# Attention and expert layers on one core: key tiles of 128 instead of 96, and products of a constant in front of five waits

### What is the reference?

```
x = x + cross attention 0(layernorm(x), context)   16 heads of 8, with pad mask and a 512 x 154 mask
x = x + block(layernorm(x))                        causal self attention, 16 heads of 8, then 4 gated experts
x = x + cross attention 1(layernorm(x), context)   16 query heads, 4 key heads, no mask, then an output product
x = x + experts(layernorm(x))                      8 gated experts of 64 hidden units and a shared one
```

### What does the change do?

1. `KT` becomes 128. The two key tiles are then keys 0 to 127 and 26 to 153, and `OVER` becomes 102. Everything sized by KT follows: weights of T products 128 columns wide, identity of the mask product 128 x 128, exponentials on 128 partitions, value products 128 rows deep. The number of instructions stays the same, and so do the 512 columns streamed.
2. A new helper `stream` issues products of the identity and a constant (`ones_b`, 512 columns, bf16) into a bank that the job behind them overwrites. They stand in front of five waits: 6 before the first S job of item 0, 34 before that of item 8, 6 before that of item 16, 6 before the first T job's wait for `max_rows` in item 0 and 12 in item 10. Ahead of them only the waits that make the bank free are taken.
3. The wait for the stacked keys of cross attention 0 moves from before the slots to behind the first of these streams; in its old place stands a wait for `ones_b`. In `t_job` the wait for `probs` comes ahead of that for `max_rows`.

```diff
-KT = 96
+KT = 128
 CT = (0, SC - KT)
 OVER = 2 * KT - SC
+STREAM_S = {0: 6, ITEMS: 34, 2 * ITEMS: 6}
+STREAM_T = {0: 6, ITEMS + 2: 12}
...
+            def stream(n, bk):
+
+                for _ in range(n):
+                    mm(bank(bk), ident_b[:, :], ones_b[:, :], start=True, stop=True)
...
             def s_job(N, hh, k):
                 layer, b, g = place(N)
                 h = 4 * g + hh
+                sj = s_index(N, hh, k)
+                bk = S_BANKS[sj % 3]
+                if hh == k == 0 and N in STREAM_S:
+                    if sj >= 3:
+                        pe.wait_ge(s_max, sj - 2)
+                    stream(STREAM_S[N], bk)
                 if g == hh == k == 0:
                     wait_stacked(pe, q_split(layer, b))
+                    if layer == CROSS0:
+                        wait_stacked(pe, SP_K0)
...
             def t_job(N, hh, k):
                 layer, b, g = place(N)
                 h = 4 * g + hh
-                if hh == k == 0:
-                    pe.wait_ge(max_rows[N % 2], 16 * (N // 2 + 1))
-                    if N == 0:
-                        pe.wait_ge(stack_fill, 16 * 4)
-                        pe.wait_ge(maskt_ready, B)
                 j, rows, q0, _ = t_jobs(layer)[k]
                 tj = t_index(N, hh, k)
                 bk = T_BANKS[tj % 2]
                 if tj >= 2:
                     pe.wait_ge(probs, tj - 1)
+                if hh == k == 0:
+                    if N == 0:
+                        pe.wait_ge(maskt_ready, B)
+                    if N in STREAM_T:
+                        stream(STREAM_T[N], bk)
+                    pe.wait_ge(max_rows[N % 2], 16 * (N // 2 + 1))
+                    if N == 0:
+                        pe.wait_ge(stack_fill, 16 * 4)
...
-            wait_stacked(pe, SP_K0)
+            pe.wait_ge(ones_ready, 1)
```

More of the change, by code:

```diff
@@ L893, in s_job @@
                 ts, w = s_jobs(layer)[k]
-                sj = s_index(N, hh, k)
-                bk = S_BANKS[sj % 3]
                 if S_BANKS[sj % 3] == CTX_BANK and sj < 3:
```

### What did one profiled run look like?

One profiled execution on the slowest core, in us unless ns is written; L12 is line 12 of the kernel. 1 busy time (PEld: TensorE's weight loads), 2 busy tenths in 40 slices (PEclk: granted clock), 3 DMA queues, 4 the chain that ended last, 5 costly groups with the idle time before them and its releaser, 6 DMA issues.

```text
span 444.6 us, 6131 instructions
## 1 busy us (share of the span) xinstructions
PE 376.3 (85%) x2244; PEld 195.2 (44%) x2244; DVE 227.4 (51%) x708; ACT 217.6 (49%) x447; POOL 22.4 (5%) x42
## 2 busy tenths in 40 slices
PE   4678999979817978799979879989769999989796
PEld 1454545533303543354544334644733334533474
DVE  5584345662407678377666022271675444562552
ACT  3413346666701585366564637265136545476531
POOL 2112000000300003000010000001001000000000
PEclk9855579998975799699988998999965555699979
DMA  6537000000440016000000000002104000000000
GB/s 206 150 106 269 7 1 4 1 3 1 101 113 0 1 34 157 28 3 3 1 3 3 2 0 0 1 0 73 35 2 107 6 1 1 2 2 1 0 25 24
DMA packets 15447, 16.44 MB, mean 37 GB/s; under 512 B 3661, under 2 KB 13810, under 8 KB 15418
## 3 DMA queue, kind: packets, MB, share of 16 engines
q1 hardware_dynamic: 11986, 12.30, 9.3%
q0 software_dynamic: 2208, 3.46, 3.2%
q10 hardware_dynamic: 1224, 0.30, 0.3%
HBM read 4.78 MB, written 0.52 MB: 12 GB/s over the span
## 4 chain that ended last, share of the span: by engine, by line
PE 61%; ACT 12%; DVE 10%; DMA 8%; SPq 4%; issue 3%; ACTq 2%
PE PS L962 12%; PE PS L939 12%; PE PS L908 8%; ACT PR L666 3%; SPq L401 3%; PE PS L941 3%; DVE nmax L1256 3%; DMA QA<-parts 3%; PE PS L972 3%; PE PS L1088 3%; DMA QA<-nrows 2%; PE PS L1160 2%; PE PS L869 2%; PE PS L1106 2%; PE PS L910 2%
## 5 line engine op out<-in xcount | busy, mean ns | idle before, releaser
L1256 DVE TENSOR_REDUCE nmax<-PS 128x2 f32<-128x308 f32 (+4 forms) x256 | 115.0, 479 | 102.4 <-PE PS L912 41.2
L666 ACT ACTIVATE PR<-PS 96x512 f32<-96x512 f32 (+4 forms) x256 | 123.2, 513 | 76.9 <-PE PS L943 33.7
L908 PE MATMUL PS<-KS,QA 72*128 72x154 bf16 (+4 forms) x256 | 71.7, 309 | 17.4 <-DMA KS<-parts 9.6
L939 PE MATMUL PS<-QA,KS 75*128 75x512 bf16 (+1 forms) x192 | 68.4, 361 | 14.4 <-ACT PR L666 6.8
L908 PEld LDWEIGHTS PS<-KS,QA 72*128 72x128 bf16 x256 | 28.7, 113 | 56.6 <-issue 27.8
L962 PE MATMUL PS<-PR,V 96*9 96x512 f32 x256 | 43.0, 751 | 0.6 <-ACT PR L666 0.6
L939 PEld LDWEIGHTS PS<-QA,KS 75*128 75x128 bf16 (+1 forms) x192 | 22.1, 115 | 34.3 <-ACT PR L666 18.4
L939 PE MATMUL PS<-QA,K 75*96 75x512 bf16 x64 | 35.3, 563 | 1.2 <-ACT PR L666 1.0
L912 PE MATMUL PS<-causal_b,ident_b 128*128 128x128 bf16 x128 | 31.0, 243 | 0.0
L656 ACT ACTIVATE O<-PS 128x512 f32<-128x512 f32 x24 | 14.2, 593 | 30.8 <-PE PS L962 30.7
L910 PE MATMUL PS<-msk,ident_b 128*128 128x154 bf16 x128 | 29.0, 276 | 0.0
(11 more groups left out here) (162 smaller groups left out, 479.1 us busy)
## 6 DMA issues: line engine op xcount, KB each, us to landing
QA<-parts SPq DMA_DIRECT2D x36, 128.0 KB
wl<-in_late SPq DMA_DIRECT2D x4, 665.5 KB, 6.1
QA<-parts POOLq DMA_DIRECT2D x18, 128.0 KB, 4.6
KS<-parts SPq DMA_DIRECT2D x12, 128.0 KB
KS<-parts POOLq DMA_DIRECT2D x6, 128.0 KB, 6.2
cst<-in_consts SPq DMA_DIRECT2D x1, 552.0 KB, 5.4
X<-in_x SPq DMA_DIRECT2D x2, 256.0 KB, 4.5
out_x<-X SPq DMA_DIRECT2D x2, 256.0 KB, 2.3
```

The source lines that it names most:

```text
L666: nc.scalar.activation(PRv[0:rows, N % 2, hh, at:at + S - q0], bank(T_BANKS[tj % 2], rows, S - q0, q0), ACT.Exp).then_inc(probs, 1)
L908: last = mm(bank(bk, P, w, w * i), q, keys, start=True, stop=layer == CROSS1)
L939: last = mm(bank(bk, rows, S - q0, q0), keys, QAv[0:TOP, b, h, q0:S], start=True, stop=layer == CROSS1)
L1256: nc.vector.tensor_reduce(nmax[:, N % 2, at:at + len(ts)], PS[:, S_BANKS[sj % 3], 0:w * len(ts)].rearrange("p (t k) -> p t k", k=w), AX.X, ...
```

### How fast was the old version?

| | us |
|---|---|
| median of 2 runs (446.98 to 447.2) | 447.09 |
| the profiled execution's own time | 446.59 |
| its span | 444.6 |
| TensorE busy, share of the span | 376.3, 85% |
| VectorE, ScalarE, GpSimd busy | 227.4, 217.6, 22.4 |

### What happened to the run time?

New time over old: 0.951, so faster.

| | before | changed |
|---|---|---|
| median, us | 447.86 (10 runs) | 427.58 (11 runs, 421.86 to 431.31) |
| profiled execution, its span | 446.59, 444.6 | 425.72, 423.7 |
| mean granted clock | 0.827 | 0.907 |

The ratio of the changed kernel to the one before is 0.951, 95% interval 0.947 to 0.955: faster by about 5%. The ratios in this document leave out disturbed executions (over 1.5% above the shortest of their kernel); the medians hold them, and the profiled executions of e7 and e9 are such ones. 417.6 was forecast with 408 to 433; profiled against profiled it was 29.5 us of gain forecast and 20.9 measured.

The account below looks back on a forecast made before the run. TensorE was taken as the bound, held at its lower clock in both cross attentions by 96-key products. Terms of -8.5, -16.8, -2.1 and -2.1 sum to -29.5 us, giving a median of 417.6, range 408 to 433.

Parts of the forecast that it names:

- main case: Whole kernel: wider tiles and streams raise TensorE's clock, 417.6 us, 408 to 427, chance 0.69.
- rival B: Clock rises, but cross attention 1 items stay at 8.25 us and item 1's maxima DMA brings a lapse: 427, chance 0.17.
- 1a: All products: the wider tile by itself costs zero, with 0.3 us either way.
- 1b: Cross attention 0 runs at the upper clock, less a new DMA wait and lapse in item 1: -8.5 us, -12.4 to -5.
- item 8's stream: 34 products before item 8's S jobs fit a 9.6 us wait and keep the clock up: -2.1 us, 0 to -6.
- item 10's stream: 12 products before item 10's T jobs put 178.0 to 184.7 at the upper clock: -2.1 us, 0 to -2.4.
- 1c: Cross attention 1: clock rises with the first value tile, items shorten: -16.8 us, -12 to -20.
- collision: Cross attention 0: item 1's maxima DMA meets the weights' load, a new wait of 2.6 to 3.8 us, taken as 3.2.
- the tick: Cross attention 1: time per item falls from 10.47 to 6.85 us, with ScalarE the next bound.
- unsure phases: Short clock lapses elsewhere, each up to 3 us, blur both ends of the main case's range.
- Rival A: Width does not lift the clock; only items 8 and 10 gain: 442.4 us, up to 447, chance 0.11.
- Rival C: Streams outlast their waits at a low clock and width doesn't help: +7.2, so 454 us, chance 0.03.

Follow-up runs that it names:

- e7: The changed kernel without the 12 products in front of item 10's T jobs; 428.1 us, ratio 0.943 to the kernel before.
- e9: Key tiles of 128, no streams, late weights held back until maxima's rows of items 1 to 4 land; 427.3 us, ratio 0.946 to the kernel before.
- e5: The changed kernel with the four pieces of late weights held until maxima's rows of items 1 to 4 land (paced weights); 420.4 us, ratio 0.935.
- e1: The changed kernel without any streams, key tiles of 128 kept; 424.1 us, ratio 0.948 to the kernel before.
- e3: The kernel before, T products on 96 keys, no streams, value products made 128 rows deep with zeros; 437.3 us, ratio 0.978.
- e4: Key tiles of 128, no streams, value products only 96 rows deep for the first tile, 64 for the second; 446.7 us, ratio 1.000.
- e10: The changed kernel with paced weights and without item 8's 34 products; 423.6 us, ratio 0.942 to the kernel before.
- e12: The changed kernel with all streams, paced weights and 3 more products in front of item 14's T jobs; 421.5 us, ratio 0.939.

### Why was the prediction right, and where it was off?

The mechanism held: wider tiles raise the clock in both cross attentions. The range held with less to spare: the main case was 408 to 427 with 417.6 in its middle, and the 427.6 measured lies at its upper end and on the 427 of rival B. The terms, profile against profile:

| step | forecast | measured |
|---|---|---|
| 1a, the tile's own cost | 0 | none seen: 25.0 us for 204 products in 62 to 88, 0.123 each, against 0.121 |
| 1b, cross attention 0, to item 7's rows | -8.5 | -6.6 |
| item 8's stream | -2.1 | -2.8, then +1.9 by item 10 |
| item 10's stream | -2.1 | -2.1 |
| rest of the self attention | 0 | -1.1 |
| first expert stretch, 15 to 16 | 0 | +3.9 |
| 1c, cross attention 1, 16 to 23 | -16.8 | -14.5 |
| after it | 0 | +0.4 |
| sum | -29.5 | -20.9 |

**1b** named the right new wait and mis-sized it. I bounded the DMA of item 1's rows by the two longest I had seen under load, 4.66 and 5.92 us. It took 7.27: it lands with the end of the 2.66 MB of weights, so the end of that load was the bound, not another DMA's duration. The trace of the kernel before had this to be read: its own item 1's DMA, issued at 41.05, landed at 46.0, 0.5 us behind the weights. So a landing at 46 and a wait of some 5 us could have been forecast. The lapse behind it was a whole one (44.2 to 51.0), where I took 0.7 us, nearer to none. e5 shows the price of both: 7.0 us by item 7, which makes the cross attention's part 13.6 with paced weights, close to the 12.4 that I had for it without a collision. A part of it may come from the streams: in e1, without them, the clock was up for only 2.5 us when this wait began at 43.9, and there was no lapse.

**1c**: the tick was better than forecast, 6.52 against 6.85, but ScalarE alone is not the next bound. From 347.7 to 354.2 TensorE is busy 6.15 of 6.50 us and ScalarE 4.97, with 0.73 more for its DMA issue, and the chain of waits over two items goes to TensorE for 48% and to ScalarE and its queue for 43%. And I had the clock rise with the first value tile, and it rose 7.7 us behind the first one's start (333.4 to 341.1), in e1 after 2.3. When it rises is the term that I treated as known and that varied most. My own rows held a warning that I passed over: I took the self attention's quick rise (4.49 us busy in 178.0 to 184.7) as the rule for tiles of 128, but the same layer had stayed at the lower clock for 23.8 us with 15.62 us of work (126.8 to 150.6). The other clue, that full 128 x 128 transposes brought the rise at 62, does not hold either: in cross attention 1 of the kernel before transposes from 347.28 to 378.70 left the clock down until 386.1.

**The streams** of items 8 and 10 did in their places what I said, and the sum took what follows them as fixed. Short lapses fell elsewhere: one at 153.4, and three in the expert stretch (from 235.3, 245.6, 259.2) where the kernel before had one (266.7). I had written that unsure phases blur both ends, and gave them no sign.

Rival A (width is not it) is refuted by e1, e3 and e4. Rival B (other engines take over) holds for the DMA and the whole lapse; its items of 8.25 us in cross attention 1 did not come. That its 427 is so near is in part luck: cross attention 1 gained 2.5 us more than it had, and the expert stretch took 3.9 back, which it did not have. Rival C did not occur: the clock was up at item 8's wait and its 34 products took 7.5 us of it.

**The best version** is e5, the change with paced weights: median 420.4 us against 427.6. Its ratio, 0.935 (0.916 to 0.953), overlaps that of the changed kernel, so the whole-run gain is not told apart; the 7.0 us by item 7 is in its trace, and in e10's and e12's (item 7's rows at 94.9 and 95.2).

### What carries over to other kernels?

If TensorE is busy without gaps and its granted clock is still low, look at how much of the array its products fill, rows and columns both, before looking for idle time: widening a tile by overlap cost no time that shows here, rows of zeros only their clearing, and an item of cross attention 1 went from 10.47 to 6.52 us. When a stage is about to run at twice its speed, list every transfer that is hidden by its slowness, and bound each by the end of the load that it runs beside. Products of a constant in a wait keep the clock for the work right behind, but count the gain only at the end of the kernel.

### What did the runs show of the hardware?

The lower clock held at 98% busy (43.53 of 44.30 us, before) with value tiles 96 rows deep, and in all four kernels with value tiles of 96 rows or less it lasted 61.4 us in cross attention 1. With tiles of 128 throughout it lasted between 17 and 44 us under the same products in the same order, and came back once (e7, 13.28 of 13.60 us busy). The same 96-key products ran on at the upper clock where it was up already (26.00 us busy of 26.00 in 62 to 88, before), so these runs say more of what raises the clock than of what keeps it up. Executions of the changed kernel lie up to 9.4 us apart (421.9 to 431.3); whether that comes from this was not measured, since one execution of each kernel was profiled. A value tile took 1.90 us at the lower clock on 96 rows and on 128. A DMA of 12 KB took 2.2 us where next to nothing ran beside it (e5, DMA share 0.02 from 38.8 to 41.0) and 7.27 behind a load of 2.66 MB.
